# Attention, experts and normalisation in one program: a ring of eight token groups, the statistics, the normalising and the second half's routing in other steps, and all sums made in the output tensor

## The chip, the cores and the metric

The program runs on one core of a Trainium2 chip. The metric is the device time of one execution in microseconds (us), the median of three runs: 1151.07 us for the kernel before. A core has five engines that run programs of their own and meet at semaphores: PE (TensorE, the matrix unit, with its weight loads as PEld), DVE (VectorE), ACT (ScalarE), POOL (GpSimd) and SP (SyncE, which here only issues transfers).

## The reference

Input and output are 32 sequences of 256 tokens with 128 features (8192 tokens). Each token is normalised; attention with 16 heads of 64 and a feed-forward layer of eight experts, of which each token uses two, beside a shared expert, both read the normalised tokens, and their sum goes onto the input. The softmax of the attention runs over the queries (axis 2 of the scores), under a causal mask.

```python
def reference(x, ...):
    xn = _layernorm(x)                       # per token, no scale or shift
    return x + attn(xn) + ffn(xn)

def attn(source):                            # H = 16, dk = 64
    q, k, v = (einsum('bld,hdk->bhlk', source, W) + b  for each of q, k, v)
    scores = einsum('bhqd,bhkd->bhqk', q, k) / sqrt(dk)
    attn = softmax(scores + mask, axis=2)
    out = einsum('bhqk,bhkd->bhqd', attn, v)
    return heads(out) @ Wc + bc

def ffn(xt):                                 # E = 8, top 2, F = 128
    scores = softmax(xt @ gate_w.T)
    idx = top_k(scores + gate_b, 2)
    cw = sum over the two chosen of one_hot(idx) * scores[idx]
    h1, h3 = xt @ w1[e].T + b1[e], xt @ w3[e].T + b3[e]      # 2F wide
    a = swiglu(h1 * h3)   # g = min(h[::2], 7); l = clip(h[1::2], -7, 7); g*sigmoid(1.702 g)*(l+1)
    routed = sum over e of cw[:, e] * (a @ w2[e].T + b2[e])
    return routed + shared                   # the shared expert has the same form
```

## The kernel before

**Steps.** Every engine's program is a prologue and then a loop of `dstep(k)`, k = 0 to 127 and a few more to drain. Four steps make one sequence b = k // 4, and d = k % 4 counts in it: a step works on four of the sixteen heads. PE projects q, k and v, forms the scores, multiplies probabilities by values and projects the heads; DVE masks the scores and takes their maximum (line 1262), ACT takes the exponentials (672), DVE the reciprocal of their sums (1271), which scales the values (1280) and so lets PE go on. In every step with d = 0 the shared expert runs on one sequence, and in d = 1, 2, 3 of the sequences 7 to 30 a unit of two tiles of 128 routed tokens runs beside the attention: 72 units, 144 tiles. The order inside an engine is the order of the code; nothing is scheduled by a program.

**Token groups.** The 8192 tokens are 16 groups of four tiles. A group's x lies in `xg`, a ring of two slots; SP loads it, POOL normalises it in place (`normalise`, 349 to 359), SP stores it as `xn_dram`, and PE transposes it (`turn_xn`, 825) in the steps of `group_turns`. Its transposes are split in two parts, stored as `xnT_dram` for the later steps, and multiplied by the gate weights (833 to 844); DVE adds these up as logits (`sum_logits`).

**Statistics.** For mean and variance x is loaded a second time, into `xs`, a ring of three blocks of eight tiles. DVE runs `statistics` (1100) on three blocks in the prologue and on one in each of the steps 0 to 4. ACT takes the square root for the first 24 tiles in the prologue (630) and for the other 40 in step 5.

**Routing.** In two halves of 32 tiles DVE takes the maximum, the softmax, finds and weighs first and second choice, counts, places, ranks, and makes slot numbers (`subtract_max` to `place_second`, 1164 to 1242), for half 0 in the steps 9 to 14 and for half 1 in 22 to 27. In a step, `route_early` stands in the middle of DVE's work and `route_late` at its end, directly ahead of the next step's first mask. POOL scatters 64 slot rows of each half (`scatter_slots`, 550), of half 1 two in each step but d = 3 from step 28 on. It gathers a tile's tokens (`gather`, 561) a step before PE turns them (997, 1004).

**Sums.** `sum_dram` is a copy of x, made by SP in the steps 3 to 6 (`init_sum`). POOL adds to it the output of a sequence (`add_seq`, 580) and, by an indirect transfer, that of a tile (`add_tile`, 574); each addition waits until the one before has landed (`before_add`). A tile that isn't full has padding rows, which add to a row behind the 8192. SP copies `sum_dram` to the output in three pieces (`copy_out`, issued at 429): half of the rows in step 80, 3840 rows and the last 256 at the end.

## Time and profile before

| what | value |
|---|---|
| three runs | 1149.96, 1151.07, 1151.15 us |
| profiled execution | 1150.63 us, its span 1148.6 us |
| granted TensorE clock, mean of the span | 0.971 of full speed |
| PE | 1070.9 us busy (93%) |
| PEld | 931.6 us (81%), lies beside PE |
| DVE | 841.0 us (73%) |
| ACT | 869.7 us (76%) |
| POOL | 587.1 us (51%) |
| chain that ended last | PE 80%, DVE 6%, ACT 5%, issue 4%, DMA 3% of the span |
| DMA | 67.86 MB, mean 59 GB/s |

Busy time is the time in which an engine executes something; the issue of a transfer by SP isn't counted, while POOL's work on an indirect transfer is. The chain that ended last is followed back from the last instruction through what released each. A matmul's end is modelled, so a busy PE isn't PE at its peak.

### The profile page before, as it was taken

The numbers are of one execution on the slowest core, as the hardware profiler recorded it, in microseconds if no ns is written. First come the engines' busy times: TensorE is split into PE (matmuls) and PEld (weight loads), VectorE is DVE, ScalarE is ACT, GpSimd is POOL, SyncE is SP. The second block draws the span as 40 slices with busy tenths as digits, with TensorE's granted clock in tenths as the row PEclk, the third lists the DMA queues.
The fourth block names the chain that finished last, engine by engine and source line by source line (L and its number), as shares of the span: only waits on it lengthen the run. The fifth ranks groups of instructions, "written<-read, shape, count | busy, mean of one in ns | idle before, by whom it ended". The sixth has DMA issues, their size and how long they took to land.

```text
span 1148.6 us, 29218 instructions
## 1 busy us (share of the span) xinstructions
PE 1070.9 (93%) x9088; PEld 931.6 (81%) x9088; DVE 841.0 (73%) x3491; ACT 869.7 (76%) x3119; POOL 587.1 (51%) x562
## 2 busy tenths in 40 slices
PE   3886988998899999999999999999999999999994
PEld 1775877786688888888888888888888888888883
DVE  6565787658777777777777777777777777777772
ACT  2565755775588888888888888888888888888883
POOL 2311214876236666767666755355555545544522
PEclk9798998999999999999999999999999999999997
DMA  9555421331112222222222222322222222222213
GB/s 231 150 170 162 133 71 38 89 99 20 27 23 41 25 41 40 40 35 39 41 27 39 41 43 41 104 41 33 33 42 41 38 34 41 41 29 36 41 18 89
DMA packets 91315, 67.86 MB, mean 59 GB/s; under 512 B 18114, under 2 KB 84837, under 8 KB 91022
## 3 DMA queue, kind: packets, MB, share of 16 engines
q0 software_dynamic: 38208, 23.38, 15.8%
q1 hardware_dynamic: 44638, 38.44, 11.2%
q10 hardware_dynamic: 8320, 4.19, 1.4%
q8 instruction: 77, 1.26, 0.4%
q14 instruction: 72, 0.59, 0.2%
HBM read 39.32 MB, written 35.01 MB: 65 GB/s over the span
## 4 chain that ended last, share of the span: by engine, by line
PE 80%; DVE 6%; ACT 5%; issue 4%; DMA 3%; ACTq 0%; POOLq 0%; SPq 0%; DVEq 0%
PE p_o L937 14%; PE p_sa L878 8%; PE p_v L779 7%; PE p_v L781 5%; PE p_v L780 5%; PE p_sk L883 4%; ACT probs L672 4%; PE p_qk L1018 3%; PE p_sb L878 3%; PE p_qk L779 2%; PE p_qk L780 2%; PE p_qk L781 2%; PE p_acc L781 2%; PE p_acc L779 2%; PE p_acc L780 2%
## 5 line engine op out<-in xcount | busy, mean ns | idle before, releaser
L672 ACT ACTIVATE probs<-masked_s,neg_max 128x256 f32<-128x256 f32 (+1 forms) x1024 | 452.7, 445 | 201.3 <-DVE neg_max L1262 201.3
L574 POOL DMA_INDIRECT sum_dram<-raw,slots x144 | 228.7, 1588 | 244.3 <-DMA sum_dram<-raw,slots 179.5
L937 PE MATMUL p_o<-probs,vs 128*64 128x256 f32 (+1 forms) x2048 | 197.4, 335 | 4.4 <-DVE vs L1280 2.8
L672 ACT ACTIVATION_READ_ACCUMULATOR probs<-masked_s,neg_max 128x1 f32 x1024 | 194.4, 190 | 0.0
L937 PEld LDWEIGHTS p_o<-probs,vs 128*64 128x64 f32 x2048 | 128.6, 138 | 60.2 <-DVE vs L1280 5.5
L883 PE MATMUL p_sk<-qk 64*128 64x128 f32 x1024 | 175.6, 294 | 0.0
L561 POOL DMA_INDIRECT raw<-xn_dram,slots x144 | 144.1, 1001 | 58.9 <-issue 42.0
L550 POOL DMA_INDIRECT slots_dram<-pairs,slot_row x128 | 126.6, 989 | 76.4 <-DVE slot_row L1231 38.9
L878 PE MATMUL p_sa<-qk 64*128 64x256 f32 x512 | 151.7, 419 | 2.4 <-DVE hgl L1297 2.4
L883 PEld LDWEIGHTS p_sk<-qk 64*128 64x128 f32 x1024 | 149.0, 195 | 5.9
L878 PE MATMUL p_sb<-qk 64*128 64x256 f32 x512 | 138.6, 393 | 0.0
L1262 DVE CUSTOM_DVE_ANT_0 masked_s<-p_sa,mask 128x256 f32<-128x256 f32 x256 | 98.3, 420 | 55.0 <-PE p_sa L878 54.0
L1339 DVE TENSOR_TENSOR headsT<-p_o,headsT 128x512 fp32r<-128x512 f32 x128 | 88.5, 691 | 60.3 <-ACT headsT L683 60.3
L1262 DVE CUSTOM_DVE_ANT_0 masked_s<-p_sk,mask 128x128 f32<-128x128 f32 x512 | 117.6, 286 | 0.0
L878 PEld LDWEIGHTS p_sa<-qk 64*128 64x128 f32 x512 | 89.4, 194 | 24.2 <-issue 16.3
L1262 DVE CUSTOM_DVE_ANT_0 masked_s<-p_sb,mask 128x256 f32<-128x256 f32 x256 | 97.8, 420 | 0.7
L1280 DVE TENSOR_TENSOR vs<-p_v,rdenom 128x512 f32<-128x512 f32 x128 | 88.5, 691 | 5.1 <-DVE rdenom L1271 0.8
L878 PEld LDWEIGHTS p_sb<-qk 64*128 64x128 f32 x512 | 90.2, 196 | 0.0
L1271 DVE RECIPROCAL rdenom<-denom 128x8 f32<-128x8 f32 x128 | 25.9, 203 | 86.6 <-ACT probs L672 86.3
L779 PE MATMUL p_v<-xT,wqkv 128*128 128x256 f32 x256 | 85.4, 333 | 2.0 <-DVE xT L1411 2.0
L1297 DVE TENSOR_TENSOR hgl<-p_h,h 128x256 f32<-128x256 f32 x104 | 44.2, 425 | 57.5 <-ACT h L700 57.4
L779 PE MATMUL p_v<-wqkv,xT 128*128 128x256 f32 x256 | 75.1, 293 | 10.9 <-ACT qk L660 10.9
(222 smaller groups left out, 3093.3 us busy)
## 6 DMA issues: line engine op xcount, KB each, us to landing
xnT_dram<-xnT SPq DMA_DIRECT2D x32, 256.0 KB, 2.5
xT<-xnT_dram SPq DMA_DIRECT2D x30, 256.0 KB
xg<-in_L_attn_source SPq DMA_DIRECT2D x16, 256.0 KB, 3.2
xs<-in_L_attn_source ACTq DMA_DIRECT2D x8, 512.0 KB, 6.8
xn_dram<-xg SPq DMA_DIRECT2D x16, 256.0 KB, 3.4
sum_dram<-yout POOLq DMA_DIRECT2D x32, 128.0 KB
raw<-xn_dram,slots POOLq DMA_INDIRECT x144
sum_dram<-raw,slots POOLq DMA_INDIRECT x144
```

The source lines that it names most:

```text
L550: pool.indirect_dma_start(out=slots_dram[h][:, :], out_offset=bass.IndirectOffsetOnAxis(ap=slot_row[:, h, c, t:t + 1], axis=0), in_=pairs[ ...
L561: pool.indirect_dma_start(out=xu[:, u.r % 2, i, :], out_offset=None, in_=xn_dram[:, :], in_offset=bass.IndirectOffsetOnAxis(ap=slots[:, t, ...
L574: pool.indirect_dma_start(out=sum_dram[:, :], out_offset=bass.IndirectOffsetOnAxis(ap=slots[:, 2 * u.r + i, 0:1].bitcast(U32), axis=0), in ...
L672: ins = act.activation(probs[:, k % 2, x, hh, cols], masked_s[:, x, hh, cols], ACT.Exp, bias=neg_max[:, x, hh, kt:kt + 1], scale=-1.0, acc ...
L779: pe.matmul(dst, stat[0], mov[0], start=start, stop=False, **kw)
L780: pe.matmul(dst, stat[1], mov[0], start=False, stop=False, **kw)
L781: return pe.matmul(dst, stat[0], mov[1], start=False, stop=stop, **kw)
L878: return pe.matmul(p_s[hh][:, x * L:(x + 1) * L], qk[rows, x, 1, 0:P], qk[rows, x, 0, :], start=True, stop=True, skip_group_check=True)
L883: return pe.matmul(p_sk[:, (2 * hh + x) * P:(2 * hh + x + 1) * P], qk[rows, x, 1, P:L], qk[rows, x, 0, P:L], start=True, stop=True, skip_g ...
L937: ins = pe.matmul(p_o[rows, x * L + kt * P:(x + 1) * L], vs[:, k % 2, kt, x * P + DK * hh:x * P + DK * (hh + 1)], probs[:, k % 2, x, hh, Q ...
L1262: ins = dve.tensor_tensor_reduce(out=masked_s[:, x, hh, cols], in0=scores, in1=mask[:, 0:QCOLS[kt]], scale=-SCALE, scalar=-MASKED, op0=ALU ...
L1280: dve.tensor_tensor(vs[:, k % 2].rearrange("p t (h k) -> p t h k", h=4), p_v[:, :].rearrange("p (t h k) -> p t h k", t=KT, h=4), rdenom[:, ...
```

## The change

**A ring of eight.** `xg` gets eight slots and serves the statistics too; `xs` and the second load of x go away. ACT's queue loads the groups 0 to 5 at the start and SP 6 and 7; group g + 8 is loaded once group g has been stored and transposed.

**Statistics in four parts.** The groups 0 to 3 are done in the prologue, in two parts with a root each; the rest by `stats_at` in the steps 0, 1, 2 and 5 to 10, with roots in the steps 3 and 11. POOL normalises by the table `normalise_at`, several steps ahead of the transposes, whose steps change too (`group_turns`). The prologue is put in another order: Wv's transposes go to banks that nothing holds, and the shared expert's weights and the gate come after the first projection.

**Routing.** Half 1 moves to the steps 26 to 36, one function a step, all of it in `route_late`; the counts are copied out of `p_h` by two copies (`take_counts`). Half 0 stays in its steps.

**Scatters.** Half 0 has five in each of the steps 14 to 25; half 1 has two in every step from 37 to 68, those with d = 3 among them.

**Sums.** `sum_dram` and `copy_out` go away. Quarters of x are copied into the output itself in the steps 5, 12, 28 and 30, and all additions go there. The padding rows' index lies beyond the bounds that the indirect addition is now given, so that those rows are dropped.

```diff
-            xs, stats: rings of XS = 3 blocks of 2 * GROUP tiles
-        xg = sb("xg", [P, 2, GROUP, P])
+        stats = sb("stats", [P, 2, GROUP, 6])
+        xg = sb("xg", [P, XG, GROUP, P])
```
```diff
-        group_turns = (0, 1, 2, 4, 5, 6, 8, 9, 10, 14, 16, 17, 18, 20, 21)
+        group_turns = (0, 1, 2, 4, 5, 6, 8, 16, 17, 18, 20, 21, 22, 24, 25)
-        max_at, first_at, second_at = (9, 22), (10, 23), (11, 24)
-        count_at, place_at, place_second_at = (12, 25), (13, 26), (14, 27)
+        stats_at = {0: (4, 5), 1: (6, 7), 2: (8, 9), 5: (10,), 6: (11,), 7: (12,), 8: (13,), 9: (14,), 10: (15,)}
+        root_at = {3: 2, 11: 3}
+        normalise_at = {4: (4,), 5: (5,), 6: (6,), 8: (7,), 9: (8,), 10: (9,), 12: (10, 11, 12), 13: (13, 14, 15)}
+        quarter_at = {5: 0, 12: 1, 28: 2, 30: 3}
+        max_at, count_at = (9, 26), (12, 32)
+        SCATTER_FROM = (14, 37)
...
             if h == 0:
-                return (4 if k in group_turns or k == 26 else 6) if 14 <= k <= 26 else 0
-            return (2, 2, 2, 0)[k % DS] if k >= DS * FIRST_R else 0
+                return (4 if k == 26 else 5) if SCATTER_FROM[0] <= k <= 26 else 0
+            return 2 if k >= SCATTER_FROM[1] else 0
...
         def normalise(eng, g):
-            eng.wait_ge(rstd_done, 2 if g < 2 * STATS_FIRST else 4)
-            eng.wait_ge(xg_in[g % 2], 16 * (g // 2 + 1))
+            eng.wait_ge(rstd_done, 2 * part_of_group[g] + 2)
+            eng.wait_ge(xg_in[g % XG], 16 * (g // XG + 1))
...
+            def reload_x(g):
+                sp.wait_ge(xnT_done, g - XG + 1)
+                sp.wait_ge(xn_stored[g % XG], 16)
+                load_x(sp, g)
...
-                sp.dma_start(sum_dram[lo:hi].rearrange("(a r) d -> a (r d)", a=P), ...).then_inc(sum_init, 16)
+                sp.dma_start(out_rows[lo:hi].rearrange("(a r) d -> a (r d)", a=P), ...).then_inc(sum_quarter[k], 16)
...
-                if k == DS * (HALF_SEQS + 4):
-                    need = max(adds_of_tile[RD - 1, 1], adds_of_seq[HALF_SEQS - 1]) + 1
-                    sp.wait_ge(added, 16 * need)
-                    copy_out(0, TOKENS // HALVES)
...
-            sp.wait_ge(added, 16 * (adds_of_seq[END_R - 1] + 1))
-            copy_out(TOKENS // HALVES, END_R * L)
             sp.wait_ge(added, 16 * (adds_of_seq[B - 1] + 1))
-            copy_out(END_R * L, TOKENS)
-            sp.wait_ge(out_stored, 48)
...
             def add_tile(u, i):
                 pool.wait_ge(yu_ready, 2 * u.r + i + 1)
+                if i == 0 and u.r % RD == 0:
+                    for q in (0, 1) if u.r == 0 else (2, 3):
+                        pool.wait_ge(sum_quarter[q], 16)
                 before_add(adds_of_tile[u.r, i])
-                pool.indirect_dma_start(out=sum_dram[:, :], ...,
-                                        in_=yu[:, u.r % 2, i, :], in_offset=None, compute_op=ALU.add).then_inc(added, 16)
+                pool.indirect_dma_start(out=out_rows[:, :], ...,
+                                        in_=yu[:, u.r % 2, i, :], in_offset=None, bounds_check=TOKENS - 1, oob_is_err=False,
+                                        compute_op=ALU.add).then_inc(added, 16)
...
             def dstep(k):
-                g = group_at(k)
-                if g is not None:
+                for g in normalise_at.get(k, ()):
                     normalise(pool, g)
...
-                if stats_at(k - 1) == GROUPS // 2 - 1:
-                    take_root(1)
+                if k in root_at:
+                    take_root(root_at[k])
...
+            def take_counts(h):
                 dve.wait_ge(counted, h + 1)
                 then(dve.tensor_copy(count[:, :, :], p_h[:, HT * E:2 * HT * E].rearrange("p (t e) -> p e t", e=E)))
+                then(dve.tensor_copy(score[:, :, :], p_h[:, 0:HT * E].rearrange("p (t e) -> p t e", e=E)))
...
+            def route_late(k):
+                for h in range(HALVES):
+                    if k == max_at[h]:
+                        subtract_max(h)
+                    if k == count_at[h]:
+                        take_counts(h)
...
+                if k == 27:
+                    gate_softmax(1)
+                if k == 28:
+                    find(1, 0)
+                if k == 29:
+                    weigh_choice(1, 0)
+                if k == 30:
+                    find(1, 1)
+                if k == 31:
+                    weigh_choice(1, 1)
+                    end_choices(1)
+                if k == 33:
+                    place(1)
+                if k == 34:
+                    rank(1)
+                if k == 35:
+                    place_first(1)
+                if k == 36:
+                    place_second(1)
```

On POOL, around the steps 36 to 40, the kernel before has these rows between an addition of d = 2 and the next of d = 0 (`slots_dram` are scatters, `raw<-xn_dram` gathers, `sum_dram<-raw` or `out<-raw` additions of a tile):

```order
L574 DMA sum_dram<-raw,slots 8320x128
L550 DMA slots_dram<-pairs,slot_row 9216x2
L561 DMA raw<-xn_dram,slots 128x128 x4
L574 DMA sum_dram<-raw,slots 8320x128
```

In the changed kernel POOL has this at the same place:

```order
L566 DMA out<-raw,slots 8192x128
L539 DMA slots_dram<-pairs,slot_row 9216x2
L550 DMA raw<-xn_dram,slots 128x128 x2
L539 DMA slots_dram<-pairs,slot_row 9216x2 x2
L550 DMA raw<-xn_dram,slots 128x128 x2
L566 DMA out<-raw,slots 8192x128
```

Two scatters stand between the gathers of step d = 3 and those of step d = 0. On DVE, the end of step 28 and the first mask of step 29 read so in the kernel before (`hgl` belongs to the shared expert, `masked_s` opens the next step):

```order
L1271 RECIPROCAL rdenom<-denom 128x8
L1280 TENSOR_TENSOR vs<-p_v,rdenom 128x512
L1286 TENSOR_TENSOR xuT<-p_o,xuT 128x256
L1262 ISA masked_s,neg_max<-p_sa,mask 128x256
```

And in the changed kernel:

```order
L1258 RECIPROCAL rdenom<-denom 128x8
L1267 TENSOR_TENSOR vs<-p_v,rdenom 128x512
L1273 TENSOR_TENSOR xuT<-p_o,xuT 128x256
L1167 TENSOR_REDUCE red<-ranked 128x32
L1168 TENSOR_TENSOR scratch<-ranked,red 128x256
L1169 TENSOR_TENSOR scratch<-scratch,first_key 128x256
L1170 TENSOR_REDUCE red<-scratch 128x32
L1171 TENSOR_TENSOR hit<-first_key,red 128x256
L1249 ISA masked_s,neg_max<-p_sa,mask 128x256
```

The search for the first choice (`find`) now stands between the scaled values and the next mask.

## Rows read from the trace of the kernel before

**Rows 1.** Five stretches: window, us, busy of PE, PEld, DVE, ACT, POOL; PEclk, DMA, GB/s
```profile
31.80:137.90 106.10, 85.32 (x681) 73.66 (x680) 65.41 (x317) 63.83 (x218) 24.27 (x55) 0.86 0.49 149
137.90:197.40 59.50, 49.96 (x403) 42.69 (x402) 48.97 (x182) 35.49 (x128) 14.54 (x19) 0.91 0.22 61
197.40:285.60 88.20, 78.67 (x679) 68.21 (x678) 60.67 (x251) 59.77 (x212) 68.77 (x85) 0.96 0.28 73
285.60:379.80 94.20, 88.96 (x760) 77.18 (x758) 72.24 (x298) 70.93 (x259) 43.28 (x39) 0.98 0.16 29
379.80:1102.10 722.30, 722.30 (x6261) 634.77 (x6260) 553.78 (x2264) 606.08 (x2197) 414.12 (x331) 1.00 0.25 40
```

**Rows 2.** PE's waits in 31.8 to 137.9, 137.9 to 197.4, 197.4 to 285.6: total, times, longest
```profile
PE p_h L825 <- issue: 16.3, 5, 6.0
...
PE p_h L825 <- issue: 1.3, 1, 1.3
...
PE p_h L825 <- issue: 4.3, 3, 1.9
```

**Rows 3.** POOL's waits over the span
```profile
POOL xg L353 <- DMA xg<-in_L_attn_source: 48.5, 7, 21.3
```

**Rows 4.** Single steps: step 19, steps 24 and 25, steps 26 to 28
```profile
225.70:232.80 7.10, 7.10 (x67) 6.33 (x66) 3.60 (x18) 5.54 (x20) 6.02 (x10) 1.00 0.25 77
264.80:285.60 20.80, 16.05 (x127) 13.47 (x126) 17.99 (x68) 12.15 (x47) 14.12 (x14) 0.92 0.14 24
285.60:312.80 27.20, 22.93 (x188) 19.10 (x187) 20.88 (x87) 15.34 (x57) 6.35 (x7) 0.94 0.12 26
```

**Rows 5.** DVE in order of time: start, us, engine line op, the first masks of two steps
```profile
296.69 0.42 DVE L1262 CUSTOM_DVE_ANT_0 masked_s<-p_sa,mask 128x256 f32<-128x256 f32 x1
307.18 0.42 DVE L1262 CUSTOM_DVE_ANT_0 masked_s<-p_sa,mask 128x256 f32<-128x256 f32 x1
```

**Rows 6.** Nine stretches of DVE that hold half 1's routing: the last, and their sum
```profile
303.59:307.18 3.59, 3.28 (x11) 1.00 0.04 8
sum 19.38, DVE 17.72; mean DVE 1.97
```

**Rows 7.** DVE's waits from 404.6 to 1068.9, 80 steps
```profile
DVE masked_s L1262 <- PE p_sa L878: 25.8, 58, 0.7
```

**Rows 8.** Statistics of one block of eight tiles; the root of step 5
```profile
87.30:89.64 2.34, 2.11 (x21) 1.80 (x22) 2.27 (x17) 0.00 (x0) 0.00 (x0) 1.00 0.69 202
94.25:97.09 2.84, 0.53 (x5) 0.32 (x3) 0.00 (x0) 2.80 (x3) 0.00 (x0) 0.64 1.27 384
```

**Rows 9.** POOL in order of time, in brackets its idle time before and what ended it
```profile
406.04 1.61 POOL L574 DMA_INDIRECT sum_dram<-raw,slots  x1 [0.30 <-ACT raw L721]
...
416.78 1.01 POOL L561 DMA_INDIRECT raw<-xn_dram,slots  x1 [0.30 <-issue]
...
431.94 0.98 POOL L550 DMA_INDIRECT slots_dram<-pairs,slot_row  x1 [0.30 <-issue]
...
439.06 1.62 POOL L574 DMA_INDIRECT sum_dram<-raw,slots  x1 [1.06 <-ACT raw L721]
...
640.21 1.63 POOL L574 DMA_INDIRECT sum_dram<-raw,slots  x1 [0.31 <-issue]
```

**Rows 10.** PE: the second transposition of the tile gathered at 416.78
```profile
428.69 0.38 PE L1004 MATMUL p_o<-ident,raw 128*128 128x128 f32 x2
```

**Rows 11.** The end: a landing in the chain, the last addition's issue, the copies
```profile
1132.68 3.54 DMA sum_dram<-yout
...
1138.14 1.22 POOL L580 DMA_DIRECT2D sum_dram<-yout  x1 [4.18 <-ACT yout L696]
...
L429 SPq DMA_DIRECT2D out<-sum_dram x3: 488/507/527, 736.2 to 1144.9; - x3
...
DMA to landing us min/median/max: 2.1/8.1/9.7
```

**Rows 12.** ACT: the table load ahead of the prologue's root, and its idle time before
```profile
17.50 1.28 ACT L630 ACT_TABLE_LOAD   x1 [17.50 <-DVE stats L1103]
```

More of the change, by code:

```diff
@@ L26 @@
 GROUP = 4
-XS = 3
+XG = 8
 HALVES = 2
@@ L229, in build @@
         sum_init = sem("sum_init")
+        sum_quarter = [sem(f"sum_quarter{q}") for q in range(4)]
         slots_init = sem("slots_init")
-        xs_in = [sem(f"xs_in{i}") for i in range(XS)]
         stats_done = sem("stats_done")
@@ L235, in build @@
         rstd_done = sem("rstd_done")
-        xg_in = [sem(f"xg_in{i}") for i in range(2)]
+        xg_in = [sem(f"xg_in{i}") for i in range(XG)]
         xn_done = [sem(f"xn_done_{name}") for name in ("first", "later")]
-        xn_stored = [sem(f"xn_stored{i}") for i in range(2)]
+        xn_stored = [sem(f"xn_stored{i}") for i in range(XG)]
         xnT_done = sem("xnT_done")
@@ L461, in dstep @@
                     store_xnT(g)
-                if k in range(3, 7):
-                    init_sum(k - 3)
+                    if g < XG:
+                        reload_x(g + XG)
+                if k in quarter_at:
+                    init_sum(quarter_at[k])
                 e = at(w13_turns, k)
@@ L537, in _ @@
             pool.memset(gate_raw[:, ROW:P], 0.0).then_inc(gate_fixed, 1)
+            normalise(pool, 1)
             fix_w13(0)
+            for g in (2, 3):
+                normalise(pool, g)
             def scatter_slots(h, k, first, some):
@@ L630, in take_root, with split_wqkv @@
                 act.activation(rstd[:, cols], rstd[:, cols], ACT.Sqrt).then_inc(std_done, 1)
-            for g in range(XS + STATS_FIRST):
-                load_stats(g)
+            for g in range(6):
+                load_x(act, g)
             take_root(0)
-            for i in range(3):
+            def split_wqkv(i):
                 act.wait_ge(qkv_turned, i + 1)
@@ L753, in dstep @@
                     tanh(u)
-                g = stats_at(k - 1)
-                if g is not None and g + XS < GROUPS // 2:
-                    load_stats(g + XS)
                 h = at(max_at, k)
@@ L1098, in _, with statistics @@
             dve.tensor_copy(before[:, :], before_f[:, :])
[L1100 to L1108 removed]
+            def statistics(groups):
+                for n, g in enumerate(groups):
+                    dve.wait_ge(xg_in[g % XG], 16 * (g // XG + 1))
+                    for t in range(GROUP):
+                        ins = dve.bn_stats(stats[:, n, t, :], xg[:, g % XG, t, :])
+                    ins.then_inc(stats_done, 1)
+                dve.wait_ge(stats_done, groups[-1] + 1)
+                for n, g in enumerate(groups):
+                    for t in range(GROUP):
+                        ins = dve.bn_aggr(moments[:, GROUP * g + t, :], stats[:, n, t, :])
+                if groups[-1] + 1 in [z for _, z in PART_GROUPS]:
+                    ins.then_inc(rstd_done, 1)
+                    add_eps(part_of_group[groups[-1]])
             def add_eps(part):
@@ L1130, in split_w13, with split_wqkv @@
                 ins.then_inc(wT_lo, 1)
-            for g in range(STATS_FIRST):
-                ins = statistics(g)
-            ins.then_inc(rstd_done, 1)
-            add_eps(0)
-            invert_std(0)
-            normalise(dve, 0)
-            for i in range(3):
+            def split_wqkv(i):
                 dve.wait_ge(qkv_hi, i + 1)
@@ L1379, in dstep @@
                 heads_rest(k - 1)
-                for h in range(HALVES):
-                    route_early(h, k)
+                route_early(k)
                 if u.there:
@@ L1394, in dstep @@
                     split_w13(at(w13_turns, k), p_o)
-                g = stats_at(k)
-                if g is not None:
-                    ins = statistics(g)
-                    if g == GROUPS // 2 - 1:
-                        ins.then_inc(rstd_done, 1)
-                        add_eps(1)
-                if stats_at(k - 1) == GROUPS // 2 - 1:
-                    invert_std(1)
+                if k in stats_at:
+                    statistics(stats_at[k])
+                if k in root_at:
+                    invert_std(root_at[k])
                 if group_at(k - 1) is not None:
                     sum_logits(group_at(k - 1))
-                for h in range(HALVES):
-                    route_late(h, k)
+                route_late(k)
+            statistics((0, 1))
+            invert_std(0)
+            normalise(dve, 0)
+            split_wqkv(0)
+            split_wqkv(1)
             split_xnT(0)
@@ L1411, in _ @@
                 dve.tensor_copy(xT[par][:, 1, :], xnT[1][:, 0, par * L:(par + 1) * L].bitcast(F32)).then_inc(first_xT, 1)
-            split_w13(E, p_sa)
+            statistics((2, 3))
+            split_wqkv(2)
+            invert_std(1)
+            split_w13(E, p_o)
             dve.wait_ge(gate_hi, 1)
```

159 lines of the change are left out of this document (71 added, 88 removed).

## Prediction

> **What bounds the kernel now.** I first read the table of stretches [rows 1]. From step 37 on (379.8 us) PE is busy in all of 722.3 us, 87 steps of 8.30; nothing of the change can shorten those, unless POOL or DVE comes too late. The time that is not PE's lies ahead of step 37: PE is idle for 20.8 of 106.1 us in the steps 0 to 9, 9.5 of 59.5 in 10 to 15, 9.5 of 88.2 in 16 to 25, 5.2 of 94.2 in 26 to 36. Then PE's waits: in the first ten steps 16.3 us are five waits of the groups' transposes for POOL's normalising, 1.3 and 4.3 us follow later [rows 2]. POOL itself waited 48.5 us for x to be loaded into the ring of two [rows 3]. In single steps [rows 4] a step without unit or expert takes PE 7.10 us; the steps 24 to 28, which hold half 1's routing, take 48.0 us where 8.3 + 3 x 7.1 + 8.3 = 37.9 would do.
>
> The second chain is DVE's with ACT: mask, exponentials, reciprocal, scaled values, next mask. From the first mask of step 27 to that of 28 are 10.49 us [rows 5], of which 3.59 are the late routing at the end of step 27 [rows 6]: the chain needs 6.9, against PE's 7.10. So work that DVE does at the end of a step is exposed nearly one for one, and the slack in a full step is what DVE waits for PE's scores, 25.8 us over 80 steps or 0.32 a step [rows 7].
>
> **The change part by part**, against the profiled 1150.6 us (the median is 0.4 higher).
>
> *Prologue.* The first root waited until 17.50 us for three blocks of statistics [rows 12]; now it waits for one, and a block is 2.34 us [rows 8]. At most 2 x 2.34 = 4.7 us go. But the transposes of the last weights, the shared expert's parts and the gate still precede step 0, and now the second part of the statistics too. Bounds -4.7 and +2.3 (the second block alone); I take -1.9, below the middle, since the reordered prologue also drops waits of PE. That puts step 0 at 29.9 us.
>
> *Steps 0 to 9.* The waits of 16.3 us [rows 2] go, as POOL normalises up to four steps ahead and the loads start at once. What is late next is the DVE chain, which had rested in those waits: I let 1.4 us come back. Statistics there grow from 40 tiles to 44, 4 x 2.34 / 8 = +1.2. The one root stays (step 5 before, 3 after). Sum -13.7. Bounds -15.1 (nothing comes back) and -8 (half of the waits turn into waits of DVE).
>
> *Steps 10 to 15.* Added: four tiles of statistics 1.2, the second root in the loop 2.84 [rows 8], its reciprocal and epsilon 0.4, one copy of the counts 0.45 (in size an instruction of the routing, below), together 4.9. Off: a wait of 1.3 [rows 2], and one step's share of the idle time of DVE in this stretch, (59.5 - 49.0) / 6 = 1.75 [rows 1], as each addition falls into another step. +1.8; bounds 0 and +4.9. In sentences of its own: the page "ScalarE: Activation LUTs" of the Trainium skill, section "What ACT_TABLE_LOAD costs", puts a switch of tables at 1283 ns plus a drain of about 1380 ns. Here two loads and the root fill 2.84 us with ACT busy for 2.80 of it [rows 8]; there is no room for a drain. By the page the extra root would cost 2.7 us more.
>
> *Steps 16 to 25.* Gone: the 4.3 us of waits [rows 2]; the routing in the steps 24 and 25, 20.80 - 8.3 - 7.1 = 5.4 [rows 4]; the maximum at the end of step 22, 0.6. Three more groups are turned here; a step with one took PE some 0.4 more than one without: +1.2. Scatters of half 0 move by one or two places, while POOL waits for nothing late: 0. Sum -9.1; bounds -10.3 and -5.
>
> *Steps 26 to 36.* Gone: what the routing cost in 26 to 28, 27.20 - 7.1 - 7.1 - 8.3 = 4.7 [rows 4]. Added: all of half 1's routing, at the end of steps. Nine functions took 19.38 us [rows 6], 62 instructions, so 0.31 each; the maximum (two instructions and a wait) and the two copies of counts that join, +1.3, give 20.7. It is exposed but for the slack: 0.32 in each of eleven steps [rows 7], 3.5, and 0.5 for PE's idle time in this stretch beyond those 4.7 [rows 1]. So 20.7 - 4.7 - 3.5 - 0.5 = +12.0. Bounds: +1 if each function, some 2 us, found the cover that the early part found before, and +16 with no cover.
>
> *Scatters in step d = 3.* This is the part with no wait of its own today. POOL's cycle of four steps: from the addition at 406.04 to that at 640.21 are seven cycles, 33.45 each, against PE's 33.2; the wait of the first (1.06, for ACT) is gone in the last (0.31, issue) [rows 9]. POOL is at its limit there: each addition waits for the landing of the one before. A scatter occupies it for 0.98 + 0.30 [rows 9]; the two new ones stand where POOL issues gathers, with no landing to hide under, so a cycle takes 33.45 + 2.56 = 36.0, 2.8 more than PE's. Eight cycles, steps 37 to 68: 22.5 us behind. The buffer: a gather issued at 416.78 lands about 3.3 later (a landing took 3.54 [rows 11]), and PE turns that tile at 428.69 [rows 10], so 8.6 are free; and 0.8 of the first cycle's wait. PE loses 22.5 - 8.6 - 0.8 = 13.1, in the steps 50 to 70. Bounds: 0, if every idle moment of POOL takes up scatters, and 22. Once the scatters are over, POOL catches up before the end.
>
> *Additions to the output.* Their number, order and size stay. The bounds check is in no row. From below -2 us in all (padding rows don't write), from above by the nearest row: if it made an addition (1.61 [rows 9]) dearer by 0.2, six a cycle over eight cycles are +9.6. I take 0. The copies of quarters move the same bytes as before.
>
> *The end.* The last addition was issued at 1138.14; beside it ran the copy of 1920 KB, which took 8.1 us, so the last copy was issued only at 1144.9 and took 2.1; the span ended 1.6 later [rows 11]. Without copies: 1138.14 + 3.5 + 1.6 = 1143.3, so -5.3. Bounds -7 and -2 (the landing takes as long as 6 us anyhow).
>
> Sum: -1.9 - 13.7 + 1.8 - 9.1 + 12.0 + 13.1 - 5.3 = -3.1; 1150.6 - 3.1 = 1147.5, as a median of runs 1147.9, say 1147.5.
>
> **The rivals.**
> B, the scatters are hidden: POOL's waits for landings (the chain of additions) and for ACT take up the 2.56. For it: the wait of 1.06 at 439.06 [rows 9]. Against: it has gone by 640.21. Then PE loses 0 to 5: 1147.5 - 13.1 to - 8 = 1134 to 1139.
> C, half 1's routing is hidden as its early part was, since one function a step is about 2 us: +1 to +5 in place of +12.0, so 1137 to 1141. Against: the slack is 0.32, not 2 [rows 7].
> D, slower: the bounds check makes each indirect addition dearer by c. The additions are POOL's chain, with 144 of them, and 48 lie in the eight cycles in which POOL is already behind. Each 0.1 us costs PE 4.8 there. It ends above the time before from 1150.6 - 1147.5 = 3.1, plus 2.3 to be seen: c = 0.11. With 0.2 it is 1157. For it: additions are the costliest of POOL's instructions; against: it is a comparison in a loop that runs anyway.
> E, the extra root costs what the page "ScalarE: Activation LUTs" of the Trainium skill says: +2.7, 1150. As a mechanism of this kernel: ACT would stand between the table load and the exponentials of step 11 while the mask waits; the row of step 5 shows no such gap [rows 8].
> F, the ring doesn't take the waits away: normalising waits for a root (the groups 4 to 9 for that of step 3, the others for step 11's), and the groups 10 to 15 come in two bursts. Half of the 20.6 us of waits stay and the late turns hold up the routing: +10 to +16, about 1161. Against: before, POOL's idle time was the loading of x [rows 3].
> G, PE's clock: in the window of the root the granted clock is 0.64, where PE is idle [rows 8], and 0.92 and 0.94 in the routing steps [rows 4]. With eleven steps that end in a wait for DVE, at 0.94 rather than 0.98, PE would lose about 0.04 x 90 = 3.6: 1151.
>
> **How the numbers follow.** About 0.2%, 2.3 us, is what a measurement of this kernel can tell from no change. Forecast 0.45, its own range 1143 to 1152; of it 0.28 faster, 0.14 same, 0.03 slower. B 0.20 and C 0.07, faster. D 0.13, slower. E 0.03 and G 0.07, same. F 0.05, slower. Sums: faster 0.55, same 0.24, slower 0.21. The range 1134 to 1158 takes in B, C and most of D, and leaves out F, the tail of D, and B with C.
>
> **What would show it.** Step 0 at about 30 us and step 10 near 122; no waits of the transposes L825's kind for POOL; 26 starting near 263; the steps 27 to 36 at about 10 us each where a function runs, with DVE ahead of its first mask on the chain, and step 37 near 369; PE waiting for gathered tiles (L997's transposes) by 13 us in the steps 50 to 70 and nowhere later; additions still 1.6 us on POOL; the end 5 us after the last issue. The forecast is wrong if POOL keeps pace, if an addition with bounds takes over 1.7 us, or if the steps 27 to 36 stay at 8.3.

## The result and the profile after

The changed kernel takes 1181.4 us (median of four runs, 1176.3 to 1187.7) against 1151.1: the ratio of the runs is 1.0267, with a 95% interval of 1.0243 to 1.0292. I had forecast 1147.5 and a range of 1134 to 1158. The profiled execution took 1176.33 us, the fastest of the four; its span is 1174.6 against 1148.6, so 26.0 us are to be found. The page of the kernel after begins so:

```profile
span 1174.6 us, 29362 instructions
...
PE 1076.4 (92%) x9088; PEld 933.5 (79%) x9088; DVE 840.0 (72%) x3499; ACT 869.3 (74%) x3123; POOL 586.9 (50%) x562
...
PE 53%; DMA 13%; ACT 10%; issue 10%; DVE 7%; POOL 6%; POOLq 0%; SPq 0%; ACTq 0%; DVEq 0%
```

PE is busy for 5.5 us more than before, the other four within 2 us of what they were: the engines have little more to do. What is new is in the last line, the chain that ended last: DMA has gone from 3 to 13% of the span and POOL from nothing to 6%, and ACT and issue have grown too, from 5 and 4% to 10% each. The same stages as in [rows 1], and the part of the last that matters, steps 40 to 79 (columns as there):

```profile
28.10:131.20 103.10, 83.71 (x675) 72.33 (x674) 63.27 (x312) 61.74 (x212) 22.58 (x52) 0.89 0.37 108
131.20:196.30 65.10, 49.60 (x373) 41.45 (x372) 50.38 (x202) 37.45 (x133) 22.23 (x43) 0.86 0.13 35
196.30:284.80 88.50, 81.90 (x705) 71.59 (x704) 53.17 (x229) 60.56 (x215) 58.96 (x60) 0.94 0.30 81
284.80:385.50 100.70, 91.35 (x767) 78.99 (x766) 77.41 (x314) 69.34 (x256) 31.44 (x26) 0.99 0.22 54
...
414.20:767.20 353.00, 336.34 (x2883) 293.29 (x2882) 255.08 (x1041) 278.61 (x1011) 221.21 (x184) 1.00 0.23 34
```

| stage | before, us | after, us | difference | forecast |
|---|---|---|---|---|
| prologue | 31.8 | 28.1 | -3.7 | -1.9 |
| steps 0 to 9 | 106.1 | 103.1 | -3.0 | -13.7 |
| steps 10 to 15 | 59.5 | 65.1 | +5.6 | +1.8 |
| steps 16 to 25 | 88.2 | 88.5 | +0.3 | -9.1 |
| steps 26 to 39 | 119.0 | 129.4 | +10.4 | +12.0 |
| steps 40 to 79 | 332.1 | 353.0 | +20.9 | +13.1 |
| steps 80 to 123 | 365.4 | 364.9 | -0.5 | 0 |
| from step 124 on | 46.5 | 42.5 | -4.0 | -5.3 |

(The forecast for the steps 26 to 39 was made for 26 to 36.) Two things differ most: 20.1 us of gains in the steps 0 to 9 and 16 to 25 didn't come, and the loss behind POOL is 7.8 us larger; 3.8 us more were lost in the steps 10 to 15. PE's waits in the first ten steps, in 16 to 25, and from step 37 on:

```profile
PE p_h L807 <- issue: 13.7, 4, 4.4
...
PE p_h L807 <- issue: 6.6, 5, 1.9
...
PE p_o L988 <- DMA raw<-xn_dram,slots: 15.5, 11, 2.7
```

The waits of the groups' transposes, which the ring was to end, are there as before, nine times and 20.3 us, where they were 21.9 [rows 2]. The third row is new: gathered tiles that come too late.

**What the transposes wait for.** The row says "issue": the trace shows no releaser. I had read it as POOL's normalising. In order of time, one such wait in step 17 of the kernel after, with POOL's last normalising and DVE's sum of the logits of the group before:

```profile
168.18 1.77 POOL L355 TENSOR_SCALAR xg<-xg,moments,rstd 128x127 f32<-128x127 f32 x4
...
214.04 0.21 DVE L1235 TENSOR_REDUCE logits<-p_h 128x32 f32<-128x64 f32 x1
...
214.36 0.41 PE L807 MATMUL p_h<-ident,xg 128*128 128x128 f32 x2 [1.88 <-issue]
```

POOL was done 44 us earlier. PE starts 0.1 us after the logits' end. It does so in all nine waiting turns of both kernels, while the distance to POOL's last normalising is another each time, 4 to 114 us here and 0.3 to 18 us in the kernel before; step 21 of the kernel before:

```profile
236.56 2.28 POOL L356 TENSOR_SCALAR xg<-xg,moments,rstd 128x127 f32<-128x127 f32 x4
...
249.64 0.21 DVE L1248 TENSOR_REDUCE logits<-p_h 128x32 f32<-128x64 f32 x1
...
249.95 0.41 PE L825 MATMUL p_h<-ident,xg 128*128 128x128 f32 x2 [1.86 <-issue]
```

The code has it: `turn_xn` overwrites the bank `p_h` and so waits for `logits_ready` of the group before. In the step after a group's, DVE forms these logits at its very end. All nine waits stand in steps that follow a group's step. The change has nine such turns too (1, 2, 5, 6, 17, 18, 21, 22, 25), so it had nothing to take. That is a reading of the order of time; experiments 1 and 2 test it.

### The profile page after: what moved, and what is told of

It is laid out like the page before. It is cut to its first block, busy times and chain, and to the rows that moved or that the text cites. A ratio compares the mean times of both kernels' runs of the same rounds, so it can differ in the third digit from the quotient of the medians.

```text
span 1174.6 us, 29362 instructions
## 1 busy us (share of the span) xinstructions
PE 1076.4 (92%) x9088; PEld 933.5 (79%) x9088; DVE 840.0 (72%) x3499; ACT 869.3 (74%) x3123; POOL 586.9 (50%) x562
## 4 chain that ended last, share of the span: by engine, by line
PE 53%; DMA 13%; ACT 10%; issue 10%; DVE 7%; POOL 6%; POOLq 0%; SPq 0%; ACTq 0%; DVEq 0%
DMA out<-raw,slots 12%; PE p_o L919 9%; ACT probs L657 6%; PE p_sa L860 6%; PE p_v L767 5%; PE p_v L768 3%; POOL raw L550 3%; PE p_v L769 3%; PE p_sk L865 3%; PE p_sb L860 2%; PE p_qk L1002 2%; PE p_qk L767 1%; PE p_qk L768 1%; PE p_qk L769 1%; PE p_acc L767 1%
## 5 line engine op out<-in xcount | busy, mean ns | idle before, releaser
L566 POOL DMA_INDIRECT out<-raw,slots x144 | 229.5, 1594 | 263.1 <-DMA out<-raw,slots 196.1
L919 PEld LDWEIGHTS p_o<-probs,vs 128*64 128x64 f32 x2048 | 131.0, 139 | 67.4 <-DVE vs L1267 14.0
L860 PE MATMUL p_sa<-qk 64*128 64x256 f32 x512 | 154.6, 425 | 0.9 <-DVE hgl L1284 0.9
L1249 DVE CUSTOM_DVE_ANT_0 masked_s<-p_sa,mask 128x256 f32<-128x256 f32 x256 | 98.2, 421 | 61.5 <-PE p_sa L860 60.5
L1326 DVE TENSOR_TENSOR headsT<-p_o,headsT 128x512 fp32r<-128x512 f32 x128 | 88.5, 691 | 63.4 <-ACT headsT L668 63.4
L1267 DVE TENSOR_TENSOR vs<-p_v,rdenom 128x512 f32<-128x512 f32 x128 | 88.5, 691 | 4.9 <-DVE rdenom L1258 0.5
L575 POOL DMA_DIRECT2D out<-yout x32 | 41.4, 1295 | 90.0 <-DMA out<-raw,slots 45.0
```

The lines of the kernel that those rows point to most:

```text
L566: pool.indirect_dma_start(out=out_rows[:, :], out_offset=bass.IndirectOffsetOnAxis(ap=slots[:, 2 * u.r + i, 0:1].bitcast(U32), axis=0), in ...
L860: return pe.matmul(p_s[hh][:, x * L:(x + 1) * L], qk[rows, x, 1, 0:P], qk[rows, x, 0, :], start=True, stop=True, skip_group_check=True)
L919: ins = pe.matmul(p_o[rows, x * L + kt * P:(x + 1) * L], vs[:, k % 2, kt, x * P + DK * hh:x * P + DK * (hh + 1)], probs[:, k % 2, x, hh, Q ...
L1249: ins = dve.tensor_tensor_reduce(out=masked_s[:, x, hh, cols], in0=scores, in1=mask[:, 0:QCOLS[kt]], scale=-SCALE, scalar=-MASKED, op0=ALU ...
L1267: dve.tensor_tensor(vs[:, k % 2].rearrange("p t (h k) -> p t h k", h=4), p_v[:, :].rearrange("p (t h k) -> p t h k", t=KT, h=4), rdenom[:, ...
L1326: dve.tensor_tensor(headsT[1][:, k % 2, :], p_o[:, :], headsT[0][:, k % 2, :].bitcast(F32), ALU.subtract).then_inc(heads_lo, 1)
```

## The experiments

**1. Logits earlier, in the kernel after** (run 1).

```diff
                     unit_clip_linear(u)
+                if group_at(k - 1) is not None:
+                    sum_logits(group_at(k - 1))
                 invert_denom(k)
...
-                if group_at(k - 1) is not None:
-                    sum_logits(group_at(k - 1))
                 route_late(k)
```

> The changed kernel with one edit: DVE forms the logits of the previous step's token group (sum_logits) ahead of the reciprocal and the scaled values, where it waits for ACT, instead of at the end of its step. Theory L (the transposes of a group in a step that follows a group's step wait for those logits, 0.10 us after whose end they start in every waiting turn of the trace; POOL's normalising had ended long before): the nine consecutive turns (steps 1, 2, 5, 6, 17, 18, 21, 22, 25), which wait 20.3 us together in the changed kernel, lose 1.5 to 2 us each where nothing else is late, so step 37 starts 8 to 14 us earlier than at 385.5 and the time is near 1168. Rival N (they wait for POOL's normalising, as I forecast): the waits stay within 1 us and the time within 1178 to 1184. Rival M (the DVE chain of masks is as late as PE): the waits vanish from PE's list but turn into waits for DVE's masks and scaled values, step 37 less than 4 us earlier.

Measured 1155.1 us (ten runs), ratio to before 1.0043 (1.0024 to 1.0061). Steps 0 to 9 and 16 to 25:

```profile
28.80:117.80 89.00, 80.22 (x675) 70.53 (x674) 63.41 (x313) 61.66 (x213) 21.57 (x48) 0.94 0.43 124
...
182.70:260.60 77.90, 77.90 (x705) 69.33 (x704) 52.76 (x227) 61.14 (x218) 59.25 (x61) 0.98 0.35 92
```

14.1 and 10.6 us shorter; in 77.9 us PE is now never idle. Step 37 starts 25.3 us earlier, where theory L had said 8 to 14: its mechanism is borne out, its size was half. N and M fall. Not all of it reached the end. In the profiled execution, the slowest of the ten, PE lost 25.3 us in the steps 40 to 79 instead of 20.9, and another 4.6 in 80 to 99: 9.0 us were given back to POOL.

**2. The same edit in the kernel before** (run 5).

> The kernel before with the edit of the first experiment alone: DVE forms the logits of the previous step's group ahead of the reciprocal and the scaled values. Theory L (the 22.0 us of waits of the transposes in the kernel before are waits for those logits): the seven long ones (1, 2, 5, 6, 9, 17, 21) lose most of their time, step 26 starts 12 to 20 us earlier than at 285.6, and the time is 1133 to 1142. Rival N (the ring of two and POOL's normalising are the wait there, and the logits only in the changed kernel): less than 5 us, 1146 or more, with the waits still there and ending 0.1 us after POOL's last normalising.

Measured 1133.0 us, ratio 0.981 (0.977 to 0.985). The steps 0 to 9:

```profile
33.40:125.90 92.50, 84.72 (x681) 74.01 (x680) 63.63 (x313) 63.33 (x218) 24.06 (x55) 0.88 0.56 170
```

92.5 us where I had forecast 92.4 for the ring of eight; that the two agree is luck, as the forecast came from another mechanism. The time was there to be had in the ring of two, by a move of one call. Between experiments 1 and 2 stands what the change's other parts (the ring, the statistics, the normalising) give together once the logits are away: 3.5 us in this stage. Which of them gives it no run separates.

**3. Normalising late** (run 6).

```diff
-        normalise_at = {4: (4,), 5: (5,), 6: (6,), 8: (7,), 9: (8,), 10: (9,), 12: (10, 11, 12), 13: (13, 14, 15)}
+        normalise_at = {4: (4,), 5: (5,), 6: (6,), 8: (7,), 16: (8,), 17: (9,), 18: (10,), 20: (11,), 21: (12,), 22: (13,), 24: (14,), 25: (15,)}
```

> The changed kernel with POOL normalising the groups 8 to 15 in the step of each one's transposes (16 to 18, 20 to 22, 24, 25) instead of in the steps 9, 10, 12 and 13. Theory L: the early normalising brought nothing, since the transposes wait for logits: within 2 us of the changed kernel in the steps 16 to 26, unless POOL's normalising (1.7 us, behind the step's scatters of the step before) ends after the logits. In the steps 10 to 14 DVE may gain up to 2 us as POOL is idle beside it. 1177 to 1184. Rival N: each of the eight turns is 2 us or more later, 1190 and above.

Measured 1180.8 us; the steps 16 to 25 took 87.8 us against 88.5. The groups 8 to 15 were normalised early for nothing.

**4. Scatters out of d = 3, in the kernel after** (run 2).

```diff
-            return 2 if k >= SCATTER_FROM[1] else 0
+            return (3, 3, 2, 0)[k % DS] if k >= SCATTER_FROM[1] else 0
...
+                if scatters_at(1, k) > 2:
+                    scatter_slots(1, k, 2, 1)
```

> The changed kernel with half 1's scatters at three, three, two and none in the steps d = 0, 1, 2, 3: the same eight in a cycle of four steps, the same steps 37 to 68, but none between the gathers of d = 3 and d = 0. Theory S (POOL's chain of additions sets PE's waits in the steps 52 to 76, and scatters in d = 3 lengthen it by 1.28 each as they have no landing to hide under): the gap over d = 3 falls from 10.9 to 8.3 us, two other gaps grow by some 0.3, POOL's cycle falls from 37.1 to about 35, so lateness grows by 1.8 a cycle, 12 to 14 in all against a buffer of about 11: PE loses 0 to 5 us instead of 21, the time is 1160 to 1166. Rival T (the number of scatters or the slower additions count, not their place): the cycle stays above 36.5 and PE's loss above 15 us, 1176 to 1182.

Measured 1165.1 us, ratio 1.0132 (1.0113 to 1.0152). The steps 40 to 79:

```profile
413.40:753.30 339.90, 332.96 (x2883) 291.88 (x2882) 254.33 (x1041) 278.24 (x1011) 221.80 (x184) 1.00 0.24 35
```

PE loses 7.8 us there instead of 20.9, so the place alone is worth 13.1 us. Theory S had said 0 to 5: the time lies in its range, PE's loss doesn't. The gap between additions over d = 3 is 8.2 to 8.5, and 10.9 in the kernel after.

**5. Scatters into d = 3, in the kernel before** (run 10).

```diff
-            return (2, 2, 2, 0)[k % DS] if k >= DS * FIRST_R else 0
+            return 2 if k >= 37 else 0
```

> The kernel before with half 1's scatters alone changed: two in every step from 37 to 68 instead of two in d = 0, 1, 2 from 28 to 70. Theory S (place in d = 3, with no landing to hide under): the gap between additions over d = 3 grows from 8.3 to 10.9, POOL's cycle is 35.5 to 36, and PE loses 8 to 16 us in the steps 50 to 76; 1160 to 1167. Rival U (the loss needs the bounds check and the late start of POOL that the other parts of the change bring): PE loses under 4 us, 1151 to 1155.

The line also starts the scatters at step 37 instead of 28, so eight stand in a cycle of four steps instead of six; what the place is worth by itself is read from experiment 4. Measured 1178.6 us, ratio 1.0251 (1.0202 to 1.0300), above the 1160 to 1167 of theory S: this line alone costs about what the whole change costs. The steps 40 to 79 and 80 to 99, and POOL over d = 3:

```profile
401.70:755.30 353.60, 339.00 (x2882) 294.38 (x2880) 254.49 (x1041) 279.04 (x1011) 224.74 (x187) 0.99 0.24 35
755.30:928.90 173.60, 168.16 (x1442) 147.56 (x1440) 127.12 (x521) 139.35 (x505) 89.74 (x70) 0.98 0.28 50
...
580.41 1.57 POOL L574 DMA_INDIRECT sum_dram<-raw,slots  x1 [1.27 <-ACT raw L721]
582.28 0.97 POOL L550 DMA_INDIRECT slots_dram<-pairs,slot_row  x1 [0.30 <-issue]
583.56 1.11 POOL L561 DMA_INDIRECT raw<-xn_dram,slots  x1 [0.30 <-issue]
584.98 0.96 POOL L561 DMA_INDIRECT raw<-xn_dram,slots  x1 [0.30 <-issue]
586.24 1.00 POOL L550 DMA_INDIRECT slots_dram<-pairs,slot_row  x1 [0.30 <-issue]
587.55 0.97 POOL L550 DMA_INDIRECT slots_dram<-pairs,slot_row  x1 [0.31 <-issue]
588.82 0.97 POOL L561 DMA_INDIRECT raw<-xn_dram,slots  x1 [0.30 <-issue]
590.10 0.97 POOL L561 DMA_INDIRECT raw<-xn_dram,slots  x1 [0.30 <-issue]
591.37 1.63 POOL L574 DMA_INDIRECT sum_dram<-raw,slots  x1 [0.30 <-issue]
```

21.5 us in the first stretch, 7.5 in the second, where the copy of half the output in step 80 meets a POOL without lead. From 580.41 to 591.37 are 10.96 us, with no idle time but the issue's.

**6. A bounds check, in the kernel before** (run 4).

```diff
-                                        in_=..., in_offset=None, compute_op=ALU.add)
+                                        in_=..., in_offset=None, bounds_check=TOKENS - 1, oob_is_err=False,
+                                        compute_op=ALU.add)
```

> The kernel before with one edit: the indirect addition is given the bounds of the 8192 rows, so that padding rows are dropped; the sum still goes into sum_dram and is copied out. Theory D (the bounds check makes each indirect addition later by 0.2 us, which is what the changed kernel's gaps between neighbouring additions show, 4.2 against 4.0): the gaps between additions under load are 4.2, and the time is 0 to 3 us above before, as POOL's cycle has little slack there. Rival O (the output tensor as target, not the check, makes them slower): the gaps stay at 4.0 and the time within 1 us of before. Rival R (dropped rows spare writes): gaps under 4.0.

Measured 1156.3 us (1151.9 to 1162.5, ten runs), ratio 1.0049 (1.0025 to 1.0073), more than the 0 to 3 us of theory D. I took the distance of neighbouring additions of tiles where the second waits for the landing of the first, some 85 pairs in each kernel's trace: the median is 4.03 us before, 4.18 here, 4.20 in the kernel after; distances over 4.8 number 5, 11 and 8. The kernel before and this one, all additions of tiles (the second number is the mean of one in ns, the last the idle time that ended with a landing):

```profile
L574 POOL DMA_INDIRECT sum_dram<-raw,slots x144 | 228.7, 1588 | 244.3 <-DMA sum_dram<-raw,slots 179.5
...
L574 POOL DMA_INDIRECT sum_dram<-raw,slots x144 | 229.6, 1595 | 253.0 <-DMA sum_dram<-raw,slots 194.0
```

The engine's own time for an addition stays at 1.6 us: what gets longer is the landing. Where PE lost is told by the stages of this trace (the slowest of the ten executions): 3.7 us in the steps 40 to 79, and 9.9 in 80 to 99, all of it in the steps 80 to 83, beside the copy of half the output; PE waited 6.9 us there for one gathered tile. So most of the loss stands beside a copy that the kernel before took without loss.

**7. A bounds check that drops nothing** (`bounds_check=TOKENS + P - 1`, run 11).

> The kernel before with a bounds check that never drops a row (the bound is the last padding row). Theory D1 (the check itself makes the additions later): neighbouring additions are 4.2 apart as in the fourth run, the time 1152 to 1160. Rival D2 (the dropped rows do): 4.0 apart, within 1 us of before.

Measured 1162.3 us, ratio 1.0112 (1.0071 to 1.0153), the distance 4.18. So the landings are later by the check, not by the dropped rows. That this kernel is 6 us slower than that of experiment 6 is left open; both intervals lie above 1.

**8. The additions inside, without a check, in the kernel after** (the sum tensor and the three copies to the output as before the change; run 7).

> The changed kernel with the additions made, as before the change, in the internal sum tensor without a bounds check, padding rows written, and copied to the output in three pieces. Theory D (the check costs about 0.2 us an addition, and some longer landings): neighbouring additions are 4.0 apart again, POOL's cycle with scatters in d = 3 falls from 37.1 to 36, PE's loss in the steps 40 to 80 from 21 to 10 to 14 us; the end gets 3 to 5 us longer; 1173 to 1179. Rival O (the check costs nothing in this kernel, whose lateness is from the scatters alone): the loss stays at 19 to 22 and the time goes up by the tail, 1183 to 1187.

Measured 1186.1 us, ratio 1.0282 (1.0255 to 1.0309). The distance is 4.12. The steps 40 to 79:

```profile
413.20:764.60 351.40, 337.80 (x2882) 294.20 (x2880) 254.51 (x1041) 279.07 (x1011) 220.89 (x183) 0.99 0.25 35
```

PE's loss there is 19.3 us, 1.6 less than in the kernel after; then the steps 80 to 99 cost 8.4 more, at the copy. So rival O is right here: where the scatters hold POOL back, the check adds little. The distances of all traces say how small it is: the medians are 4.03 to 4.13 us in the six kernels without a check and 4.18 to 4.25 in the eight with one, and where two kernels differ in the place of the sum and the check alone (this one and the kernel after, the first two of the combined ones below), by 0.07 to 0.08.

**9. Routing of half 1 in the middle of DVE's steps, in the kernel after** (the calls for the steps 27 to 36 moved word for word from `route_late` to `route_early`; run 3).

> The changed kernel with the functions of half 1's routing in the steps 27 to 31 and 33 to 36 standing in the middle of DVE's step (where half 0's early part stands) instead of at its end. Theory P (what stands at the end of DVE's step delays the next mask nearly one for one; in the middle it falls partly into DVE's waits for ACT): steps 27 to 37 get shorter by 0.5 to 1 us each, 5 to 9 us in all, the time is 1172 to 1177. Rival Q (DVE's chain with ACT is as tight in the middle of a step as at its end once a unit or the shared expert runs, so the place is of no account): within 2 us of the changed kernel in the steps 26 to 38, 1179 to 1183.

Measured 1175.4 us, ratio 1.0214 (1.0190 to 1.0237). The steps 26 to 36 and 40 to 79:

```profile
286.40:381.50 95.10, 89.45 (x767) 78.43 (x767) 80.38 (x322) 72.21 (x261) 31.54 (x27) 0.99 0.25 58
406.80:766.10 359.30, 341.48 (x2883) 297.95 (x2882) 255.77 (x1041) 279.80 (x1011) 223.30 (x186) 0.98 0.23 33
```

The steps 26 to 39 take 120.4 us against 129.4, 9.0 less; but in the steps 40 to 79 PE loses 27.2 instead of 20.9. Of the 9.0 gained, 6.3 were given back to POOL.

**10 to 12. Together.** First the edits of the experiments 1, 4 and 9 with the sum of experiment 8 (run 8); then the same three with the additions to the output and the check (run 9); then the first once more with the copy of the first half in step 104 instead of 80 (run 12).

> The changed kernel with four edits together: logits ahead of the scaled values, scatters at three, three, two and none, half 1's routing in the middle of DVE's steps, and the sum in the internal tensor without a bounds check. If the four effects are of one another independent: -25 (logits), -16 (scatters) and -5 (routing) from 1181, the check giving 0 to 5 more and the copies at the end costing 4: 1130 to 1138. If POOL's additions become the bound again since the steps ahead of them are shorter: PE waits for gathered tiles in the steps 50 to 80, 1138 to 1146.

> The changed kernel with three edits: logits ahead of the scaled values, scatters at three, three, two and none, half 1's routing in the middle of DVE's steps; the additions go to the output with the bounds check, as in the change. Against the eighth run (internal sum, 1129.9): no copy of 2 MB at step 80, beside which a landing took 3.4 us more and PE lost 6 us in the steps 72 to 80, and no copies at the end (4 us); but additions 0.1 to 0.2 us later each. If the copies weigh more: 1122 to 1127. If the check and the longer landings weigh more (in the fourth run they cost the kernel before 6 us): PE waits for gathered tiles by 5 to 12 us in the steps 60 to 100, 1131 to 1137.

> The eighth run's kernel with the copy of the first half to the output in step 104 instead of step 80. Theory C (what PE lost in the steps 72 to 80 there, 6 us, came from the landing of one addition beside that copy, 7.4 us from addition to addition, when POOL had no lead): the loss goes, in step 104 POOL has its lead back and the copy costs PE nothing, as in the kernel before at step 80; 1123 to 1127. Rival V (the 6 us came from longer landings at the steps 68 to 76, where gaps of 5.8 to 6.0 stand in every kernel, beside the load of half 1's slots): 1128 to 1131, the same as the eighth run.

Measured 1129.9 us (ratio 0.9811, 0.9783 to 0.9838), 1132.1 (0.9844, 0.9806 to 0.9883) and 1123.8 (0.9766, 0.9743 to 0.9790). The first of the three in the steps 72 to 79, PE's waits in the two halves of that stretch, and the copy in order of time:

```profile
642.80:715.20 72.40, 68.44 (x578) 59.65 (x576) 51.31 (x209) 55.98 (x202) 35.71 (x28) 0.98 0.25 36
...
PE p_o L1005 <- DMA raw<-xn_dram,slots: 1.9, 1, 1.9
...
PE p_o L1005 <- DMA raw<-xn_dram,slots: 2.1, 1, 2.1
...
717.92 0.52 SPq L433 DMA_DIRECT2D out<-sum_dram  x1
...
728.60 1.57 POOL L582 DMA_INDIRECT sum_dram<-raw,slots  x1 [5.76 <-DMA sum_dram<-raw,slots]
```

The last of the three, the same steps, and the addition beside its copy in step 104:

```profile
645.30:711.60 66.30, 66.30 (x577) 58.34 (x576) 51.19 (x209) 55.70 (x202) 33.87 (x27) 1.00 0.25 38
...
921.51 1.56 POOL L582 DMA_INDIRECT sum_dram<-raw,slots  x1 [8.01 <-DMA sum_dram<-raw,slots]
```

In the steps 40 to 79 as a whole PE lost 5.7, 8.0 and 0 us in these three. The time of the last met theory C's forecast, but the rows refute its reason. The loss lies in the steps 72 to 77, before the copy is issued at 717.92; the long landing beside the copy cost PE nothing in this kernel, nor did the longer one in step 104. What made landings long enough in the steps 68 to 76 of the one profiled execution and not of the other stays open (theory V's place is right, its time isn't); so I claim for the later copy no gain, and for the three kernels 18 to 27 us against before. In other kernels the copy does cost PE time: step 80 alone took 14.8, 16.3, 14.0 and 14.8 us in the experiments 5 to 8 instead of 8.4, while the kernel after, with POOL about as late but no copy, took 8.4. POOL's lateness alone doesn't decide it. In the first of the three the addition of a sequence in step 76 is issued 18.8 us behind that step's start, in those four 16.0 to 18.1, and PE lost nothing beside the copy; but the copy was issued 2.7 us behind the start of step 80 there, and 3.5 to 5.5 in the four. Which of this matters stays open.

## Why the prediction was wrong

Two terms carry most of the miss: the waits of the transposes, which were put down to POOL and taken as gone, and the scatters behind which POOL comes late, whose mechanism was right and whose size was not. Stage by stage:

- *Prologue*: the direction was right, -3.7 for -1.9.
- *Steps 0 to 9, -13.7 forecast, -3.0 measured.* The step that failed is the first reading: the waits of [rows 2] were put down to POOL since POOL itself had waited for x [rows 3]. A row with "issue" names no releaser, and POOL's waits said only that POOL was early enough to wait. Experiments 1, 2 and 3 show the cause: the logits at the end of DVE's step. What was to be had was there, and a little more (89.0 us in experiment 1 against 92.4 forecast), but the ring doesn't give it.
- *Steps 16 to 25, -9.1 forecast, +0.3 measured.* The routing did leave. But 4.3 us of waits stayed (6.6 now), and of the three groups moved in here, two stand in a step that follows a group's (22 and 25) and cost 2.7 each, not 0.4: step 22 went from 7.31 to 9.99 us. Experiment 1 takes 10.6 us out of this stage, which brings it to the size forecast.
- *Steps 10 to 15, +1.8 forecast, +5.6 measured.* DVE's first mask of step 10 stands 4.6 us behind that step's start, in the kernel before 1.2 us behind it. Read by masks, from that of step 10 to that of step 16, this stage grew from 60.5 to 62.7 us. So the term was about right for DVE's chain, 2.2 us for 1.8, and 3.3 us of debt came over from step 9; the gain of 3.0 before it was no gain for DVE. The masks of both steps, before and after:

```profile
139.14 0.42 DVE L1262 CUSTOM_DVE_ANT_0 masked_s<-p_sa,mask 128x256 f32<-128x256 f32 x1 [1.02 <-PE p_sa L878]
...
199.66 0.42 DVE L1262 CUSTOM_DVE_ANT_0 masked_s<-p_sa,mask 128x256 f32<-128x256 f32 x1 [1.17 <-PE p_sa L878]
...
135.76 0.41 DVE L1249 CUSTOM_DVE_ANT_0 masked_s<-p_sa,mask 128x256 f32<-128x256 f32 x1
...
198.48 0.42 DVE L1249 CUSTOM_DVE_ANT_0 masked_s<-p_sa,mask 128x256 f32<-128x256 f32 x1 [0.98 <-PE p_sa L860]
```

- *Steps 26 to 39, +12.0 forecast, +10.4 measured.* The forecast was for the steps 26 to 36; there PE's steps grew by 6.5 us and the other 3.9 came in 37 to 39, behind the last function at the end of step 36. By DVE's first masks the whole 10.4 lie between step 26 and step 37 (104.1 us against 93.7). That routing at the end of a step is exposed but for a small slack was right; in the middle of the step it costs 9.0 less (experiment 9), which rival C had claimed for the late place.
- *Scatters, +13.1 forecast, +20.9 measured.* The mechanism was right and shown in both directions (experiments 4 and 5), its term too small; rival B, that the scatters are hidden, falls. I had reckoned 36.0 us a cycle of four steps; from the addition of a sequence in step 40 to that in step 68 are seven cycles of 37.0. With 37.0 in place of 36.0 my own sum gives 8 x 3.8 - 9.4 = 21.0 for the 20.9 measured, so the term that was mis-sized is the cycle, and not the buffer. The gap over d = 3 is 10.9 as reckoned; the rest is longer landings, several distances of 4.3 to 5.0 in a cycle. The check makes little of it: without one the same seven cycles are 36.8 each (experiments 5 and 8). Why landings are longer where POOL is late stays open. And the lateness didn't end with the scatters: the steps 68 to 79 still cost 5 us.
- *The bounds check, 0 forecast.* Rival D named it with c = 0.2; measured are 0.15 an addition in the kernel before and 0.08 in the kernel after, in the landing and not in POOL's own time, for which the argument against D holds. In the kernel before the check costs 6 us (experiment 6) and 10 (experiment 7), most of it beside the copy; in the kernel after it is worth under 2 in the steps 40 to 79 (experiment 8), as the place of the scatters had taken the lead already. So D wasn't the case that came true, though a slower time was.
- *The extra root*: rival E falls. In step 11 load, root and load stand without a gap between them, as in [rows 8]. By the Trainium skill's page "ScalarE: Activation LUTs", section "What ACT_TABLE_LOAD costs", a drain of some 1.4 us would lie at each switch. The trace agrees on the load, 1.28 us, and not on the drain: the four rows follow one another within 0.02 us.

```profile
151.50 1.28 ACT L618 ACT_TABLE_LOAD   x1
152.79 0.22 ACT L618 ACTIVATE rstd<-rstd 128x24 f32<-128x24 f32 x1
153.03 1.28 ACT L657 ACT_TABLE_LOAD   x1
154.33 0.40 ACT L657 ACTIVATE probs<-masked_s,neg_max 128x128 f32<-128x128 f32 x1
```

- *The end*, -4.0 for -5.3: the last addition was issued at 1167.27 and the span ended 7.3 later, not 5.1. The trace shows no landing for it, so what the 2.2 are stays open; it is 7.3 us in every kernel here that adds into the output.
- *Rival F*, given 0.05, came nearest: the ring doesn't take the waits away. But its reason (the roots) was wrong too.
- *Rival G*, the clock, falls: in the steps 26 to 36 the granted clock was 0.99 against 0.98 before, over the whole span 0.972 against 0.971. In the steps 10 to 15 it was lower, 0.86 against 0.91, but PE was busy no longer there than before (49.6 us against 50.0).

Sum of the misses: 10.7 + 9.4 for the waits of the transposes, 3.8 for the debt of step 9, 7.8 for POOL, 1.3 at the end, less 1.8, 1.6 and 0.5: 29.1 between the forecast of -3.1 and the measured +26.0 us.

## What to carry to other kernels

Where a wait has no releaser in the trace, list what the code waits for there and set the end of each beside the start of the waiting instruction, at every occurrence: the one that ends a constant time earlier (here 0.1 us) is the first to suspect, and an engine whose distance is another each time is not; then move it, to see whether the wait goes. A queue in which each transfer waits for the landing of the last has two kinds of places, those under a landing, which cost little, and those between, which cost in full (13.1 us lie between the two here); before work is moved into it, count which kind the new place is and what lead there is. A gain ahead of such a queue is in part given back in it (9.0 of 25.3 us in experiment 1, 6.3 of 9.0 in experiment 9), so mend the queue first.

## What the runs showed of the hardware

- An indirect, adding transfer with a bounds check lands later than one without: in the kernel before, neighbouring additions are 4.18 us apart instead of 4.03, whether rows are dropped or not, while POOL's own time for it stays at 1.6 us. Over all traces the medians are 4.18 to 4.25 with a check and 4.03 to 4.13 without.
- A copy of 2 MB from one tensor in memory to another holds up an addition beside it: from addition to addition 6.1 to 9.6 us instead of 4.0. In the kernels with the longest of these (7.4 to 9.6: the kernel before, experiment 2, the first and the last of the combined ones) PE lost nothing beside it, in the experiments 5 to 8 6.5 to 9.9 us in the steps 80 to 99.
